# Two attention stages, sixteen units each, run as one pipeline of thirty-two units

## The diff under test

The two calls of `attention` become one call with two configurations. PLAN runs over 32 units; unit u belongs to stage `u // 16` and to rows `2 * (u % 16)` of X and Y. Weights, their split parts and the vector of scales exist twice. Those of the second stage are loaded at the statistics of unit 10, multiplied and rounded to bf16 at those of unit 12, and the low parts are subtracted at those of unit 14. The statistics of a unit of the second stage wait for the residual of the same rows in the first. Projections, masks and residual are chosen by the unit's stage.

```diff
+    stages = [Stage(cfg)] + ([Stage(cfg["then"])] if "then" in cfg else [])
+    NU = BATCH * len(stages)
...
-        for period in range(-2 if gather else -1, BATCH + (4 if fin else 3)):
+        for period in range(-2 if gather else -1, NU + (4 if fin else 3)):
             unit = {r: period + d for r, d in SHIFT.items()}
             if period == 0 and not gather:
-                made.append(("weights", 0, 0, None, None))
+                made += [("weights", 0, 0, None, None), ("w_low", 0, 0, None, None)]
...
+                    if name == "stats" and len(stages) > 1 and unit[r] in (BATCH - 6, BATCH - 4, BATCH - 2):
+                        made.append((("w_load", "weights", "w_low")[unit[r] // 2 + 3 - BATCH // 2], 1, 0, None, None))
...
+        wqs = [sb("wq%d" % n, [P, 2, KT, C], BF16) for n in range(NP_)]
...
+        WF2 = sb("WF2", [P, 4, KT * C], F32) if NP_ > 1 else None
...
+                def load_weights(p):
+                    q = stages[p]
+                    if p:
+                        sp.wait_ge(S["w_lo"].sem, S["w_lo"].at(nw - 1, 1))
+                    for n in range(nw):
+                        sp.dma_start(WFS[p][:, n, :], q.w[n]).then_inc(loaded.sem, 16)
+                    sp.dma_start(VECS[p][:], q.vec).then_inc(loaded.sem, 16)
+                    if q.biased:
+                        sp.dma_start(BR[:, 0, :], q.bo.to_broadcast([P, D])).then_inc(loaded.sem, 16)
...
                 for name, u, i, b, before in PLAN:
-                    if name == "ctx" and not self_att:
-                        if u + 1 < BATCH:
+                    if name == "w_load":
+                        load_weights(1)
+                    elif name == "ctx":
+                        if u + 1 < NU and not stage(u + 1).self_att:
                             load_ctx(u + 1)
...
-                        w, t_ = (wq, xT) if name == "q" else (wk, kv_source(u))
-                        if u == 0 and name == "k" and i == 0:
-                            pe.wait_ge(S["w_lo"].sem, S["w_lo"].at(nw - 1, 1))
+                        p = u // BATCH
+                        w, t_ = (wqs[p], xT) if name == "q" else (wks[p], kv_source(u))
+                        if u % BATCH == 0 and name == "k" and i == 0:
+                            pe.wait_ge(S["w_lo"].sem, S["w_lo"].at(nw * p + nw - 1, 1))
...
-                    for n, (w, f) in enumerate(tabs):
-
-                        dve.wait_ge(S["w_hi"].sem, S["w_hi"].at(n, 1))
+
+                def weights_low(p):
+
+                    for n, (w, f) in enumerate(tabs[p]):
+
+                        dve.wait_ge(S["w_hi"].sem, S["w_hi"].at(nw * p + n, 1))
                         nc.vector.tensor_tensor(w[:, 1], f, w[:, 0], SUB).then_inc(S["w_lo"].sem, 1)
...
+                        if u >= BATCH:
+                            dve.wait_ge(S["x_done"].sem, S["x_done"].at(u - BATCH, 1))
                         step = S["stats_step"]
-                        src = [X[:, 2 * u + t, :] for t in range(2)]
+                        src = [X[:, 2 * (u % BATCH) + t, :] for t in range(2)]
...
-            att("a2", heads=16, ln=1, qbias=True, kbias=True, proj=True, kept=kept[0])
+            att("a2", heads=16, ln=1, qbias=True, kbias=True, proj=True, kept=kept[0],
+                then=layer("a3", ln=2, self=True, causal=True, proj=True, plain=True))
         if stop >= 6:
-            att("a3", heads=16, ln=2, self=True, causal=True, proj=True, plain=True)
```

More of the change, by code:

```diff
@@ L65, with __init__ @@
 ATT_DMA = ["ctx_in0", "ctx_in1", "q_moved", "k_moved", "cT_kept0", "cT_kept1"]
-class Unit:
-    def __init__(self, u, half):
-        self.u, self.half = u, half
+class Stage:
+    def __init__(self, cfg):
+        self.ln, self.w, self.vec, self.bo = cfg["ln"], cfg["w"], cfg["vec"], cfg.get("bo")
+        self.causal, self.self_att, self.kept = bool(cfg.get("causal")), bool(cfg.get("self")), cfg.get("kept")
+        self.qbias, self.kbias = cfg.get("qbias"), cfg.get("kbias")
+        self.biased = bool(cfg.get("proj")) and not cfg.get("plain")
 def attention(nc, g, S, cfg):
@@ L88, in attention @@
     scale = float(DH) ** -0.5
-    causal, self_att, mask = bool(cfg.get("causal")), cfg.get("self"), cfg.get("mask")
-    lnc, keep, kept = cfg.get("lnc"), cfg.get("keep"), cfg.get("kept")
-    qbias, kbias, relu, proj = cfg.get("qbias"), cfg.get("kbias"), cfg.get("relu"), cfg.get("proj")
+    stages = [Stage(cfg)] + ([Stage(cfg["then"])] if "then" in cfg else [])
+    NU = BATCH * len(stages)
+    mask, lnc, keep = cfg.get("mask"), cfg.get("lnc"), cfg.get("keep")
+    relu, proj = cfg.get("relu"), cfg.get("proj")
     MC = CH - 1
@@ L94, in attention, with stage @@
     ps = g["ps"]
-    own_ctx = not self_att and kept is None
-    biased = bool(proj) and not cfg.get("plain")
+    own_ctx = not stages[0].self_att and stages[0].kept is None
+    def stage(u):
+        return stages[u // BATCH]
     gather = cfg.get("gather")
@@ L127, in slots @@
             put(14, "joined", "g", 0)
-        if biased:
+        if stages[0].biased:
             put(15, "bias", "z", 0)
@@ L175, in plan @@
         made, free, turn = [], {5: [], 6: [], 7: []}, 0
-        for period in range(-2 if gather else -1, BATCH + (4 if fin else 3)):
+        for period in range(-2 if gather else -1, NU + (4 if fin else 3)):
             unit = {r: period + d for r, d in SHIFT.items()}
             if period == 0 and not gather:
-                made.append(("weights", 0, 0, None, None))
+                made += [("weights", 0, 0, None, None), ("w_low", 0, 0, None, None)]
             def live(r):
-                return 0 <= unit[r] < BATCH
+                return 0 <= unit[r] < NU
             for k in range(16):
@@ L188, in plan @@
                 for name, r, i in SLOTS[k]:
-                    if not live(r):
+                    if not live(r) or (name == "bias" and not stage(unit[r]).biased):
                         continue
                     if name == "gather" and unit[r] == 1:
-                        made.append(("weights", 0, 0, None, None))
+                        made += [("weights", 0, 0, None, None), ("w_low", 0, 0, None, None)]
+                    if name == "stats" and len(stages) > 1 and unit[r] in (BATCH - 6, BATCH - 4, BATCH - 2):
+                        made.append((("w_load", "weights", "w_low")[unit[r] // 2 + 3 - BATCH // 2], 1, 0, None, None))
                     if name in MISC:
@@ L206, in sb @@
             return ctx.enter_context(nc.sbuf_tensor(cfg["name"] + name, shape, dt))
[L208 to L211, removed]
+        NP_ = len(stages)
+        wqs = [sb("wq%d" % n, [P, 2, KT, C], BF16) for n in range(NP_)]
+        wks = [sb("wk%d" % n, [P, 2, KT, C], BF16) for n in range(NP_)]
+        wvs = [sb("wv%d" % n, [P, 2, KT, C], BF16) for n in range(NP_)]
+        wos = [sb("wo%d" % n, [P, 2, CK, D], BF16) if proj else None for n in range(NP_)]
         bq = sb("bq", [P, CK], F32)
         bk = sb("bk", [P, CK], F32)
-        BR = sb("BR", [P, 2, D], F32) if biased else None
+        BR = sb("BR", [P, 2, D], F32) if stages[0].biased else None
         QS = sb("QS", [P, B3, CH, GH, SEQ], BF16)
@@ L220, in attention @@
         MKI = sb("MKI", [P, BATCH * SEQ], I32) if mask else None
-        VEC = sb("VEC", [P, 8 + 3 * CK], F32)
+        VECS = [sb("VEC%d" % n, [P, 8 + 3 * CK], F32) for n in range(NP_)]
         VB = sb("VB", [P, CK], F32)
-        VBB = sb("VBB", [P, CK, P], F32) if biased else None
+        VBB = sb("VBB", [P, CK, P], F32) if stages[0].biased else None
+        WF2 = sb("WF2", [P, 4, KT * C], F32) if NP_ > 1 else None
         CX = sb("CX", [P, 2, 2, D], F32) if own_ctx else None
@@ L234, in attention @@
         xT = sb("xT", [P, 2, KT, SEQ], BF16)
-        cT = None if self_att else sb("cT", [P, 2, 2, KT, SEQ], BF16)
+        cT = None if stages[0].self_att else sb("cT", [P, 2, 2, KT, SEQ], BF16)
         QH = sb("QH", [P, 2, CK, SEQ], BF16)
@@ L253, in kv_source @@
         def kv_source(u):
-            return xT if self_att else cT[:, u % 2]
+            return xT if stage(u).self_att else cT[:, u % 2]
         nw = 4 if proj else 3
-        w_dram = cfg["w"]
         setup, loaded = g["setup"], g["loaded"]
[L259 to L264, removed]
+        base = setup.base
+        WFS = [PT[:].rearrange("p a n -> p (a n)").rearrange("p (w c) -> p w c", c=KT * C)] + ([WF2] if NP_ > 1 else [])
+        raws = [[W_[:, n, :].rearrange("p (k c) -> p k c", k=KT) for n in range(3)] for W_ in WFS]
+        wofs = [W_[:, 3, :].rearrange("p (k c) -> p k c", k=CK) for W_ in WFS]
+        tabs = [[(wqs[n], raws[n][0]), (wks[n], raws[n][1]), (wvs[n], raws[n][2])] + ([(wos[n], wofs[n])] if proj else [])
+                for n in range(NP_)]
+        all_loaded, at_ = [], loaded.base
+        for q in stages:
+            at_ += 16 * (nw + (2 if q.biased else 1))
+            all_loaded.append(at_)
         for n in ("w_sum", "w_hi", "w_lo"):
@@ L272, in load_ctx @@
```

(116 more changed lines are left out.)

## What the kernel has to compute

```python
def _L2_xattn_ref(query_tokens, key_value_tokens, Wq, bq, Wk, bk, Wv, bv, Wo, bo):
    q = _split_heads(query_tokens @ Wq + bq)
    k = _split_heads(key_value_tokens @ Wk + bk)
    v = _split_heads(key_value_tokens @ Wv + bv)
    scores = jnp.einsum('bhqd,bhkd->bhqk', q, k) / jnp.sqrt(jnp.asarray(hd, q.dtype))
    probs = jax.nn.softmax(scores, axis=-1)
    ctx = jnp.einsum('bhqk,bhkd->bhqd', probs, v)
    return ctx.transpose(0, 2, 1, 3).reshape(B, Q, H * hd) @ Wo + bo

def attention(x, c_attn_w, c_proj_w):        # inside _L2_ffn_ref
    q, k, v = jnp.split(x @ c_attn_w, 3, axis=-1)
    att = jnp.einsum('bhqd,bhkd->bhqk', q, k) / jnp.sqrt(jnp.asarray(hd, q.dtype))
    att = jnp.where(causal, att, jnp.asarray(-jnp.inf, att.dtype))
    att = jax.nn.softmax(att, axis=-1)
    return jnp.einsum('bhqk,bhkd->bhqd', att, v).transpose(0, 2, 1, 3).reshape(b, t, c) @ c_proj_w

x = x + _L2_xattn_ref(_layernorm(x), ctx_1024, ctx_1024, ...)    # third stage, tiles a2...
# in _L2_ffn_ref, on its input _layernorm(x):                      fourth stage, tiles a3...
x = x + attention(layernorm(x, ln1_w), c_attn_w, c_proj_w)
```

## Baseline

| | us |
|---|---|
| median of three runs | 3508.73 |
| lowest and highest of the three | 3496.87, 3514.85 |
| the profiled execution's own time | 3520.65 |
| its span in the profile | 3518.8 |

### Its profile

The page is one execution under the profiler, slowest core; times in us unless marked ns, Lnnn a source line. Parts: engine busy times, 40 slices in busy tenths (PEclk is TensorE's granted clock), DMA queues, the critical chain, the costliest instruction groups (busy, mean ns, idle before and its releaser), DMA issues. The chain is left out here.

```text
span 3518.8 us, 70742 instructions
## 1 busy us (share of the span) xinstructions
PE 2863.8 (81%) x26087; PEld 1916.9 (54%) x26206; DVE 2013.0 (57%) x4613; ACT 1672.3 (48%) x3112; POOL 1282.8 (36%) x1507
## 2 busy tenths in 40 slices
PE   5888676888789999999789877998219968999993
PEld 3554353454346666666545535665218855666672
DVE  4777554787655444433378765776814344555547
ACT  3777332666544444444257754665325523333332
POOL 6554006777200000000255546563350044555532
PEclk8999796999879999999889998999559978999995
DMA  3221002111114000000011101110233324323211
GB/s 112 71 69 53 13 1 79 62 63 61 49 56 139 1 1 1 1 1 1 28 54 58 54 32 40 46 41 28 83 127 91 96 88 100 70 67 81 60 34 48
DMA packets 211341, 190.00 MB, mean 54 GB/s; under 512 B 41840, under 2 KB 189568, under 8 KB 210848
## 3 DMA queue, kind: packets, MB, share of 16 engines
q1 hardware_dynamic: 184384, 167.44, 15.8%
q0 software_dynamic: 26624, 18.04, 2.0%
HBM read 67.09 MB, written 41.42 MB: 31 GB/s over the span
## 5 line engine op out<-in xcount | busy, mean ns | idle before, releaser
L1509 DVE TENSOR_TENSOR f1H<-f1HF,f1H 128x512 bf16<-128x512 f32 x256 | 176.7, 692 | 398.2 <-ACT f1H L1354 398.2
L1309 PE MATMUL ps<-f1w,f1H 128*128 128x256 bf16 x3072 | 379.2, 274 | 0.0
L1287 PE MATMUL ps<-f1xT,f1w 128*128 128x512 bf16 x1448 | 360.3, 384 | 12.3 <-ACT f1H L1354 6.1
L1309 PEld LDWEIGHTS ps<-f1w,f1H 128*128 128x128 bf16 x3072 | 301.9, 98 | 90.9 <-issue 1.7
L1351 ACT ACTIVATE f1HF<-ps 128x512 f32<-128x512 f32 x256 | 152.8, 597 | 333.9 <-PE ps L1287 333.8
L1287 PEld LDWEIGHTS ps<-f1xT,f1w 128*128 128x128 bf16 x1536 | 148.5, 99 | 152.7 <-issue 18.8
L1197 POOL TENSOR_TENSOR f1RS<-f1VE,neghalf 128x4 f32<-128x4 f32 x8 | 8.1, 1013 | 541.4 <-DVE f1VE L1492 541.4
L820 DVE TENSOR_REDUCE a0NM<-ps 128x2 f32<-128x512 f32 x256 | 166.4, 684 | 53.5 <-PE ps L526 53.2
L820 DVE TENSOR_REDUCE a1NM<-ps 128x2 f32<-128x512 f32 x256 | 166.4, 685 | 41.4 <-PE ps L526 40.6
L820 DVE TENSOR_REDUCE a2NM<-ps 128x2 f32<-128x512 f32 x256 | 166.0, 685 | 30.9 <-PE ps L526 28.9
L817 DVE TENSOR_REDUCE a3NM<-ps 128x1 f32<-128x128 f32 (+1 forms) x512 | 149.5, 350 | 43.2 <-PE ps L548 39.9
(11 more groups left out here) (553 smaller groups left out, 7558.2 us busy)
## 6 DMA issues: line engine op xcount, KB each, us to landing
a4KS<-a4KH SPq DMA_DIRECT2D x96, 128.0 KB
a4QS<-a4QH SPq DMA_DIRECT2D x96, 128.0 KB
slots<-zeros SPq DMA_DIRECT2D x1, 9984.0 KB, 32.4
f2XS<-slots SPq DMA_DIRECT2D x39, 256.0 KB
results<-f2XS SPq DMA_DIRECT2D x39, 256.0 KB, 2.2
f1WF<-in_f_w SPq DMA_DIRECT2D x32, 256.0 KB, 2.7
f2WF<-in_f_w SPq DMA_DIRECT2D x16, 512.0 KB, 5.3
a0KS<-a0KH SPq DMA_DIRECT2D x96, 64.0 KB
```

The lines of the kernel that those rows point to most:

```text
L1287: m = nc.tensor.matmul(ps[:, (u * NCH + i) % 2, :], w1[:, x, kt, i * P:i * P + P], xT[:, half, y, kt, :], start=(j == 0), stop=(j == len(t ...
L1309: m = nc.tensor.matmul(out, H[:, (u * NCH + i) % HR, x, t * P:t * P + P], w2[:, y, i, :], start=first, stop=(f == YC - 1 and j == 2 and no ...
L1509: nc.vector.tensor_tensor(H[:, (u * NCH + i) % HR, 1, :], HF[:, (u * NCH + i) % 2, :], H[:, (u * NCH + i) % HR, 0, :], SUB).then_inc(S["h_ ...
```

## Forecast, written ahead of the run

In steady a2, TensorE and VectorE alternate over the score banks with little room; between stages TensorE is underused. The hole's 47.8 us saving less 5 us for weight work gave net 43 us, so 3466 us, range 3449 to 3482 us.

## Timing with the edit

| | before | after |
|---|---|---|
| median, us | 3506.01 (4 runs) | 3461.74 (4 runs) |
| lowest to highest, us | 3496.87 to 3514.85 | 3459.39 to 3468.27 |
| span of the traced execution, us | 3518.8 | 3458.1 |

What follows compares the result with a forecast made beforehand.

Steps and rivals of the forecast that it cites:

- the weight work: Scaling and subtractions for a3's weights, now among full periods: up to 6.7 us on VectorE, charged at 5 us.
- The hole between the stages: From a2's last units to a3's filled roles: 107.5 us would become three full periods, 59.7 us, so 47.8 us less.
- The wait for the first stage's residual: Second stage's wait for the first's rows: long satisfied, rows finished a dozen periods before, so no cost.
- The clock might not hold without the pause: Second half's sixteen periods at clock 0.85 would take 56 us more, some 3522 us; chance of slower 0.02.
- The net: Whole kernel: 43 us less, so 3466 us; chance of faster by over 0.5% 0.94.

## Review

### Why the prediction was right

The main cause of the measured gain is the overlap of one stage's drain with the next one's fill. Putting four empty places between the stages, with all else of the change kept, brought the time back to 3503.1 us; with two it was 3484.1, with none 3461.7, beside 3506 before. So the overlap is worth 41.4 of the 44.3 us; in the traces the stretch where the stages meet went from 103.4 to 63.4 us. That the second stage no longer starts a block, loads and splits its weights in the open or clears its tiles again is worth nothing that could be measured when it comes alone (ratio to the kernel before 0.9995, interval 0.9983 to 1.0007): in the trace it saves 4.1 us of that stretch and lengthens the periods that take the weight work by 7.3.

- *The hole between the stages would become three full periods, 107.5 us to 59.7.* Right, and a little too good: it became 63.4 us, so 44.1 us went instead of 47.8. Two of the three periods, in which one stage's last units share the engines with the other's first, take 22.3 and 22.0 us instead of 19.9. In these two TensorE waited 3.2 and 1.9 us for moves of row maxima; what held the moves up was not tried. The weights are not the main reason: without any second weight work the three take 62.2 us.
- *The weight work would give back 5 us.* Right in kind, too small in the trace. The periods that hold it are 11.8 us longer in the changed kernel than in the kernel before (132.5 against 120.8 us), 7.3 and 9.0 longer in the two kernels with empty places. Taking the work out brought them back to 120.6 us, and the median down by 6.3. By the medians the 5 us fit; four runs of each kernel, 5.6 and 8.9 us apart, cannot tell them from 12. The prediction counted the engine's busy time. What it left out is that VectorE works in the order of PLAN: for 2.5 us of subtractions and the statistics behind them it takes no row maximum, TensorE runs out of score banks and waits 3.4 us, and the granted clock is 0.51 and 0.64 in the two steps of 4 us that follow. It also left out the transfer of the weights: TensorE waited 2.37 us for a move of row maxima just after it was issued, where its longest such wait in the same periods of the kernel before was 1.4.
- *The wait for the first stage's residual would cost nothing.* Right: no wait of VectorE's statistics on it shows in the trace between the stages.
- *The clock might not hold without the pause.* It held: from 2180 to 2420 us the changed kernel was granted 0.98 to 1.00 in each stretch of 40 us, and a typical period of the second stage takes 19.37 us with or without the pause.
- *The net, 43 us and 3466.* Measured 44.3 us and 3461.7. The sum came closer than its parts, and that is luck in part: the gain was put 3.7 us too high and the price of the weight work some 1 to 7 us too low, and both make the forecast net too large. Sized by the first traces the two terms give 44.1 − 11.8 = 32.3 us, and these two traces differ by 34.1 us in the stretch of the two stages. By a second trace of the kernel before that stretch is 44.0 us shorter (736.7 against 692.7), with the hole at 107.5 and 107.4 us: one trace of the kernel before differs from the other by 10 us outside the hole, about as much as the medians show beyond the 34.1. The first trace also lost 25.6 us in a later stage, which the second did not lose and which is no part of the gain. Runs of the kernel before differ by 24 us (3496.5 to 3520.5 over 15 runs). What makes the 10 us in the periods outside the hole stays open.

The Trainium skill, page "TensorE: Matmul & The Clock Gate", section "HAM oscillation — how this bites in real kernels", describes a matmul loop whose waits for DMA send TensorE back to the half clock, so that the work after each wait starts slow. This trace shows the same after a wait for VectorE: behind the 3.4 us that TensorE waited at the subtractions the granted clock was 0.51, near the lower of its two levels (1.2 of 2.4 GHz). With none, two and four empty places between the stages it was 0.96, 0.85 and 0.77 over the stretch where they meet.

### What to carry to other kernels

Where two software pipelines of the same shape follow one another, what joining them is worth can be estimated from the trace. Take the time from a period start late in the first to one at which all roles of the second are filled, and subtract the full periods that the joined order has between the same two points: here 107.5 us less three periods of 19.9, which is 47.8, with 44.1 measured. Preparation that moves into full periods was charged here by how long it stopped the tightest loop, and by the slow clock after the stop, and not by its busy time: 7.3 to 11.8 us in the traces for 4.1 us of VectorE. Small pieces between the orders of that loop are the thing to try; no run here does.

### What was not expected of the hardware

Stage a4 ran in two rhythms for one and the same program. In the first trace of the kernel before most of its steady periods took 33.9 us at a granted clock of 0.95; in a second trace of the same program, and in the traces of all the other kernels, they took 30.84 us at 1.00. In the slower rhythm TensorE stands still once in each period and the clock then falls for a few microseconds; from the first trace of the kernel before, in steps of 2 us:

```profile
3108.00:3110.00 2.00, 2.00 (x19) 1.67 (x18) 0.00 (x0) 0.60 (x1) 1.39 (x3) 1.00 0.89 220
3110.00:3112.00 2.00, 0.42 (x4) 0.18 (x2) 0.00 (x0) 0.63 (x2) 0.83 (x1) 1.00 0.91 227
3112.00:3114.00 2.00, 1.00 (x3) 0.57 (x5) 1.87 (x5) 0.69 (x2) 0.00 (x0) 0.67 0.49 87
3114.00:3116.00 2.00, 2.00 (x8) 0.55 (x6) 1.13 (x2) 0.60 (x1) 0.00 (x0) 0.50 0.29 65
3116.00:3118.00 2.00, 2.00 (x12) 1.03 (x11) 0.69 (x1) 0.60 (x1) 0.00 (x0) 0.98 0.87 199
```

TensorE works 0.42 of 2 us, and then the clock is 0.67 and 0.50. The wait there is for VectorE, 2.6 us long, against 0.6 us in the faster rhythm. What sets the rhythm in a run was not tried.
